# The first tile of every group of edges fetched by SyncE, one transfer per row, in layer one of a graph attention network

**Profiler page.** How to read it: one execution, slowest core, us unless ns; L and a number is a source line. 1 busy time by engine, 2 the same in 40 slices (tenths; PEclk the granted TensorE clock), 3 DMA queues, 4 the chain that set the end, 5 groups by cost and what they waited for, 6 DMA issues and landing times. The chain is left out here.

```text
span 3582.1 us, 34385 instructions
## 1 busy us (share of the span) xinstructions
PE 2048.6 (57%) x7324; PEld 1078.4 (30%) x7325; DVE 2461.9 (69%) x5963; ACT 158.7 (4%) x436; POOL 1908.1 (53%) x2007
## 2 busy tenths in 40 slices
PE   1221115655555555655555656555589234999999
PEld 1211101211112222211122222111135113888887
DVE  9999987776667777766767777766663345555554
ACT  0000002000000000000000000000003000100000
POOL 1410067777777777777777777777731572400000
PEclk6555556787777888777778787877775566999999
DMA  2100021111111111111111111111112114855544
GB/s 91 40 0 0 0 72 28 29 29 29 29 29 29 29 29 29 29 29 29 29 29 29 29 29 29 29 29 29 24 42 67 28 27 126 205 229 231 235 193 187
DMA packets 110722, 217.87 MB, mean 61 GB/s; under 512 B 61810, under 2 KB 65202, under 8 KB 97998
## 3 DMA queue, kind: packets, MB, share of 16 engines
q0 software_dynamic: 64416, 72.05, 11.1%
q1 hardware_dynamic: 44312, 127.39, 9.3%
q10 hardware_dynamic: 1808, 16.64, 1.2%
HBM read 101.20 MB, written 113.26 MB: 60 GB/s over the span
## 5 line engine op out<-in xcount | busy, mean ns | idle before, releaser
L1103 POOL DMA_INDIRECT layer_fetched<-table,layer_rows_now x1792 | 1723.4, 962 | 595.5 <-issue 541.4
L1150 PE MATMUL layer_ps_sum<-layer_onehot,layer_fetched 128*65 128x256 f32 (+1 forms) x3584 | 1168.2, 424 | 262.2 <-DVE layer_onehot L1288 158.0
L1288 DVE SCALAR_TENSOR_TENSOR layer_onehot<-layer_ps_weights,layer_places_now,layer_weights_now 128x256 f32<-128x256 f32 (+1 forms) x1792 | 823.9, 463 | 44.3 <-issue 43.3
L1270 DVE TENSOR_TENSOR graph_acc<-graph_acc,layer_ps_sum 65x256 f32 (+1 forms) x1792 | 711.5, 397 | 33.0 <-PE layer_ps_sum L1150 14.8
L1150 PEld LDWEIGHTS layer_ps_sum<-layer_onehot,layer_fetched 128*65 128x65 f32 x3584 | 401.6, 147 | 1018.6 <-DVE layer_onehot L1288 982.1
L1677 DVE TENSOR_TENSOR dense_results<-dense_ps,dense_fc_b 128x500 f32<-128x500 f32 x400 | 271.3, 678 | 251.4 <-PE dense_ps L1732 251.4
L1732 PE MATMUL dense_ps<-dense_w_high,dense_x_low 128*128 128x500 f32 x800 | 312.2, 390 | 0.1
L1732 PE MATMUL dense_ps<-dense_w_high,dense_x_high 128*128 128x500 f32 x800 | 311.5, 389 | 0.0
L1732 PE MATMUL dense_ps<-dense_w_low,dense_x_high 128*128 128x500 f32 x800 | 311.4, 389 | 0.0
L1129 PE MATMUL layer_ps_scores<-all_ident,layer_fetched 128*64 128x128 f32 (+1 forms) x112 | 29.5, 413 | 481.1 <-DMA layer_fetched<-table,layer_rows_now 481.1
L1200 DVE TENSOR_TENSOR layer_own_loop<-layer_ps_scores,graph_marks 64x256 f32<-64x256 f32 (+1 forms) x30 | 11.9, 398 | 384.3 <-PE layer_ps_scores L1129 384.3
(11 more groups left out here) (295 smaller groups left out, 1682.1 us busy)
## 6 DMA issues: line engine op xcount, KB each, us to landing
out<-dense_results SPq DMA_DIRECT2D x80, 1250.0 KB, 4.4
layer_fetched<-table,layer_rows_now POOLq DMA_INDIRECT x1792, 2.4
dense_raw<-in_L_rec_fc_w ACTq DMA_DIRECT2D x4, 2500.0 KB, 12.4
update_inverse<-inverses POOLq DMA_DIRECT2D x50, 128.0 KB, 2.8
dense_fc_b<-in_L_rec_fc_b ACTq DMA_DIRECT2D x5, 1250.0 KB, 13.0
table<-sort_table SPq DMA_DIRECT2D x1, 3369.1 KB
table<-update_rows SPq DMA_DIRECT2D x25, 134.0 KB, 2.7
sort_nodes<-in_L_rec_service_emb SPq DMA_DIRECT2D x1, 3125.0 KB
```

The source lines that it names most:

```text
L1103: nc.gpsimd.indirect_dma_start(fetched[:, r, :], None, table, bass.IndirectOffsetOnAxis(ap=rows_now[:, r:r + 1], axis=0)).then_inc(landed[ ...
L1150: nc.tensor.matmul(ps_sum[r % SLOTS][0:LOADS, 0:heads * P], fetched[:, half * rows + r, 0:LOADS], onehot[:, r % SLOTS].rearrange("p h c -> ...
L1270: v.tensor_tensor(to, to, ps_sum[q % SLOTS][0:LOADS, 0:heads * P].rearrange("p (h c) -> p h c", h=heads), ALU.add).then_inc(added, 1)
L1288: v.scalar_tensor_tensor(out=onehot[:, r % SLOTS, :, :], in0=lane_close.unsqueeze(1).to_broadcast([P, heads, P]), scalar=places_now[:, r:r ...
```

**Starting point.**

| What | Value |
| --- | --- |
| Time, median of 3 runs | 3583.16 us (3580.51 to 3583.24) |
| Profiled execution, its own time | 3583.83 us |
| Its span in the trace | 3582.1 us |
| VectorE (DVE) busy | 2461.9 us (69%) |
| TensorE (PE) busy | 2048.6 us (57%) |
| GpSimd (POOL) busy | 1908.1 us (53%) |
| Gathers of both layers (L1103) | 1792, busy 1723.4 us, idle before them 595.5 us |

**Task.**

```python
src = jnp.concatenate([edge_index[0], loops])
dst = jnp.concatenate([edge_index[1], loops])
def gat_conv(x, src, dst, W, att_src, att_dst, bias, heads):
    h = (x @ W).reshape(N, heads, Fout)
    a_s = jnp.einsum('nhc,hc->nh', h, att_src)
    a_d = jnp.einsum('nhc,hc->nh', h, att_dst)
    e = jax.nn.leaky_relu(a_s[src] + a_d[dst], NEG_SLOPE)
    m = jax.lax.stop_gradient(jax.ops.segment_max(e, dst, num_segments=N))
    ex = jnp.exp(e - m[dst])
    denom = jax.ops.segment_sum(ex, dst, num_segments=N)
    alpha = ex / (denom[dst] + 1e-16)
    msg = h[src] * alpha[:, :, None]
    out = jax.ops.segment_sum(msg, dst, num_segments=N)
    return out.reshape(N, heads * Fout) + bias
```

**Patch.** SyncE (SP) fetches the first tile of every group in layer one. VectorE copies the row numbers of tile 0 and tile 64 of each block to a tensor of its own, `singles`, which SP stores in DRAM (in front of the stores of the marks). In the loop SP loads the 128 numbers of a group from DRAM into a one-partition tile, loads them 32 at a time into its registers, and issues one transfer of one row (276 bytes) for each. GpSimd issues the other 63 gathers of the group; TensorE waits for both. The store of the granules moves from SP's to ScalarE's (ACT's) queue.

```diff
+singles = tiles_of(room(BLOCKS * P).bitcast(I32))
 def sync_marks(sp):
     sp.wait_ge(rows_ready, len(parts))
+    for half in range(2):
+        sp.dma_start(dram["singles"].rearrange("(b t) e -> t b e", t=2)[half:half + 1],
+                     singles[half * ROWS:half * ROWS + 1, :, :]).then_inc(singles_out, 16)
...
+            dve.wait_ge(step, mine.n - 1)
+            for half in range(2):
+                of = slice(half * ROWS, half * ROWS + 1)
+                mine.did(v.tensor_copy(singles[of, lo:hi, :], row[of, lo:hi, :]))
...
 @block.gpsimd
-    for r in range(half * rows, (half + 1) * rows):
+    for r in range(half * rows + alone, (half + 1) * rows):
         nc.gpsimd.indirect_dma_start(fetched[:, r, :], None, table, ...).then_inc(landed[half], 16)
...
 @block.sync
     meanwhile["sync"](sp)
+    sp.wait_ge(meanwhile["singles_out"], 32)
+    def two_groups(i):
+        for half in range(2):
+            sp.dma_start(single_rows[:, half, :], dram_singles[bass.ds(2 * i + half, 1), :]
+                         ).then_inc(list_in, 16)
+        wait_alone(sp, list_in, 32 * i + 32, sp_passed)
+        for half in range(2):
+            wait_alone(sp, summed, (2 * i + half + 1) * rows, sp_passed)
+            for e in range(0, P, REG_BATCH):
+                _, batch = nc.values_load_multi_w_load_instructions(
+                    single_rows[0:1, half, e:e + REG_BATCH], engines=[mybir.EngineType.SP], ...)
+                for n, at in enumerate(batch):
+                    sp.dma_start(fetched[e + n:e + n + 1, half * rows, :], table[bass.ds(at, 1), :]
+                                 ).then_inc(single_landed[half], 16)
+    each_group(sp, 2, groups_most, always, count, two_groups)
...
 @block.tensor
-    wait_alone(pe, landed[half], (i + 1) * (16 * rows), pe_passed)
+    if alone:
+        wait_alone(pe, single_landed[half], (i + 1) * (16 * P), pe_passed)
+    wait_alone(pe, landed[half], (i + 1) * (16 * (rows - alone)), pe_passed)
```

More of the change, by code:

```diff
@@ L577, in index_tiles @@
     marks_in = m.sem("marks_in")
+    singles_out = m.sem("singles_out")
     def sync(sp):
@@ L648, in marked @@
         eng.wait_ge(marks_in, 16 * 6)
-    return {"sync": sync, "sync_marks": sync_marks, "tensor": tensor, "scalar": scalar, "vector": vector, "marked": marked}
+    return {"sync": sync, "sync_marks": sync_marks, "tensor": tensor, "scalar": scalar, "vector": vector, "marked": marked,
+            "singles_out": singles_out}
 def index_asked(nc, dram, keep):
@@ L828, in sync_keys, with store_packed @@
         sp.dma_start(keys, dram["keys"][1:1 + P * COLS].rearrange("(p c) -> p c", p=P)).then_inc(keys_in, 16)
-    def sync_packed(sp):
-        sp.wait_ge(packed_ready, 1)
-        sp.dma_start(dram["granules"].rearrange("(p g) e -> p (g e)", p=P), packed).then_inc(granules_out, 16)
+    def store_packed(act):
+        act.wait_ge(packed_ready, 1)
+        act.dma_start(dram["granules"].rearrange("(p g) e -> p (g e)", p=P), packed).then_inc(granules_out, 16)
     def gpsimd(pool):
@@ L870, in scalar @@
         nc.scalar.copy(edges, edge).then_inc(converted, 1)
+        store_packed(act)
         act.wait_ge(bounds_ready, 1)
@@ L988, in vector @@
         dve.sem_inc(chosen_ready, 1)
-    return {"sync_keys": sync_keys, "sync_packed": sync_packed, "gpsimd": gpsimd, "fetch": fetch, "tensor": tensor,
+    return {"sync_keys": sync_keys, "gpsimd": gpsimd, "fetch": fetch, "tensor": tensor,
             "scalar": scalar, "vector": vector}
@@ L1027, in each_group, with sum_messages @@
             run(always, most)
-def sum_messages(nc, table, keep, marks, acc, heads, stage, rows, groups_most, always, count=None, meanwhile=None):
+def sum_messages(nc, table, keep, marks, acc, heads, stage, rows, groups_most, always, count=None, meanwhile=None,
+                 dram_singles=None):
     with ExitStack() as stack:
@@ L1089, in sum_messages @@
         added = m.sem("added")
+        alone = 1 if meanwhile else 0
+        if alone:
+            single_rows = m.sbuf("single_rows", [1, 2, P], I32)
+            list_in = m.sem("list_in")
+            single_landed = [m.sem("single_landed_even"), m.sem("single_landed_odd")]
+            sp_passed = m.sem("sp_passed")
         meanwhile = meanwhile(m, ps_sum, rows_now, rows_copied, added) if meanwhile else {}
@@ L1115, in _ @@
                 meanwhile["sync"](sp)
+                sp.wait_ge(meanwhile["singles_out"], 32)
[8 more added lines that the diff above has]
+                            _, batch = nc.values_load_multi_w_load_instructions(
+                                single_rows[0:1, half, e:e + REG_BATCH], engines=[mybir.EngineType.SP], min_val=0,
+                                max_val=NODES, skip_runtime_bounds_check_because="rows are nodes or the one beyond")
+                            for n, at in enumerate(batch):
+                                sp.dma_start(fetched[e + n:e + n + 1, half * rows, :], table[bass.ds(at, 1), :]
+                                             ).then_inc(single_landed[half], 16)
+                each_group(sp, 2, groups_most, always, count, two_groups)
         @block.tensor
@@ L1765, in declare @@
     d["out"] = nc.dram_tensor("out", [BATCH, NODES], F32, kind="ExternalOutput").ap()
-    for name, shape, dt in (("keys", [1 + P * COLS], I32), ("granules", [GRANULES, GRANULE], I32), ("rank_of", [P * P, 1], I32),
+    for name, shape, dt in (("keys", [1 + P * COLS], I32), ("singles", [GROUPS, P], I32), ("granules", [GRANULES, GRANULE], I32), ("rank_of", [P * P, 1], I32),
                             ("table1", [LOOP_PARTS * P, ROW1], F32),
@@ L1812, in sync @@
                         index["sync_marks"](sp)
-                        choose["sync_packed"](sp)
                     def tensor(pe):
@@ L1827, in meanwhile @@
                     return {"sync": sync, "gpsimd": choose["gpsimd"], "fetch": choose["fetch"], "tensor": tensor,
-                            "scalar": scalar, "vector": vector}
+                            "scalar": scalar, "vector": vector, "singles_out": index["singles_out"]}
                 sum_messages(nc, dram["table1"], keep, keep["marks"], acc, HEADS1, "layer1", ROWS, GROUPS, GROUPS,
-                             meanwhile=meanwhile)
+                             meanwhile=meanwhile, dram_singles=dram["singles"])
                 update_nodes(nc, dram, keep, acc)
```

**Predicted.** The prediction took GpSimd's issuing of gathers to bound layer one's loop. From 3583 us it took off 32 us for 26 gathers of 1.248 us and added 1 us for the prologue: 3552 us, range 3543 to 3690 us.

**Effect.** The edit saved 0.85% of the run time.

The changed kernel takes 3551.57 us (median of 4 runs, 3551.05 to 3555.12) against 3583.20 us before (4 runs, 3580.51 to 3583.94). The ratio is 0.9915, with a 95% interval of 0.9898 to 0.9932: 31.6 us, 0.9% faster. The profiled execution took 3555.12 us (span 3553.4 us).

A forecast was written before the change was run, and what follows sets the result against it.

The forecast's parts named there:

- one gather in 64 leaves the engine that sets the pace: Layer one's loop on GpSimd: one gather of 1.248 us less in each of 26 groups saves 32.4 us.
- The sums do not hinder a shorter group: TensorE in layer one: work on a group takes some 65 us and is hidden, with 14 us to spare.
- 128 rows fit on SyncE: SyncE in layer one: 0.45 us per row, about 60 us per group with the list's load, under GpSimd's 78.6 us.
- The way to the other side: SyncE in layer one: back-to-back transfers at 0.72 us per row bound the loop, 320 us more; chance of slower overall 0.27.
- The milder loss: GpSimd in layer one: gathers 20 ns slower beside the row transfers give back 33 us; no separate chance given.
- The prologue: Before the loop: VectorE's copies and the store, beside a first group GpSimd takes 80 us to fetch, counted as 1 us.

**Why the prediction was right.**

The forecast was 3552 us, between 3543 and 3690 us; the kernel takes 3551.57 us, 31.6 us less than before. The mechanism was right as well as the number. The agreement to half a microsecond is partly luck, since single runs of the kernel lie 4 us apart and the forecast counted 1 us for additions whose cost no run can tell from nothing.

- **The main cause: one gather in 64 leaves the engine that sets the pace.** The forecast was that GpSimd bounds the loop of layer one, with a gather every 1.248 us, so that 26 gathers fewer give 32.4 us, all on the path. The trace shows the loop over 32.4 us earlier with the pace unchanged (802 gathers in 1000 us, 801 before), and a group takes 78.7 us where it took 79.9 us. With the gathers left out and nothing put in their place, 24 fewer in all (the sums then use old rows), the kernel took 3553.7 us where 3553 us was worked out. With the gathers kept and everything else of the change added, it took 3584.8 us against 3582.6 us, ratio 1.0005 (0.9996 to 1.0015). The gain is the removal alone.
- **The sums do not hinder a shorter group.** The forecast gave TensorE's and VectorE's work on a group about 65 us of 79.9 us, with 14 us to spare. TensorE still waits for the gathered rows in every group, 13.9 us where it was 15.0 us: the shorter group came out of this wait.
- **128 rows fit on SyncE: right, with an issue priced well by two errors that cancel.** The forecast was 0.40 us for an issue and 0.05 us for loading a number, 0.45 us per row, 60 us per group and 18 us to spare. A row cost about 0.475 us: 32 transfers in a row take 13.03 us, which is (13.03 - 0.22) / 31 = 0.413 us from one to the next, and a load of 32 numbers 2.12 us, 0.066 us each. In the 0.413 us the issue itself is 218 ns, not the 332 ns of the dense layer's large stores, so the sum had 114 ns too much; but 413 - 218 - 37 - 29 = 129 ns lie between the recorded instructions, which it had left out. That 0.40 us was so near to 0.413 us is luck. SyncE's group is about 63 us, 3 us over the forecast, and it waits 15.3 us per group for the buffer.
- **The way to the other side was real, with its step in another place.** It was that SyncE, with 0.60 us for a small issue and 0.72 us per row, needs 92 us per group and the time becomes 3903 us, a time that the forecast's own range left out. No issue of a row here took over 0.27 us. But with 64 more row transfers per group, to a tile that nobody reads, 192 in all, SyncE took 94.1 us and the kernel 3954 us, with TensorE waiting for SyncE's rows alone. The reserve ends at 160 rows: with those SyncE took 78.9 us beside GpSimd's 78.6 us, and the kernel 3556.7 us. The 0.60 us were read from the load of a weight matrix of 32 KB at the start of the kernel, which was a poor measure for a transfer of 276 bytes.
- **The milder loss, gathers slowed by the row transfers, did not come.** A gather's mean was 944 ns and its spacing 1.248 us with and without the 3,328 row transfers. The Trainium skill, page "DMA: Bandwidth & Descriptors", section "Issuing engines are not separate DMA queues", says that DMAs of all issuing engines run on the same 16 DMA engines, and that issuing from several saves only the time on the sequencer. The trace agrees with the second: the time of issuing was the bound here, 1.248 us per gather on GpSimd, and it is what was saved. The DMA engines had room: they were busy for 15% of a stretch of the loop before. They show 17 to 18% in the changed kernel, but 15% with all 64 gathers and the same row transfers, and 15 to 16% with 160 rows, so the rise belongs to the one profiled execution, the slowest of its four.
- **The prologue**: 1 us was counted. The first gather started at 469.96 us against 470.10 us, and between 469.72 and 471.40 us in the three other kernels with the same additions; what the additions cost in all, 2.2 us by the medians, can't be told from nothing.

**What to carry to other kernels.**

Where one engine's issue time sets the pace of a loop, each issue moved off it is worth the time from one issue to the next, here 1.248 us, as long as the engine that takes it over stays under the loop's new period: work out both cycles, the second with the spacing of its instructions and not only their durations. Here one gather of 1.25 us on GpSimd is paid for with 61 us on an idle engine, so that one tile in 64 fits. A second would not, as an estimate from these numbers: two tiles are 256 rows, 122 us against the 77 us that 62 gathers take. And a removal run alone and an addition run alone, which add up to the change, settle the cause of a 0.9% difference better than any reading of the totals.

**What the runs showed that was not expected.**

- A single-row transfer from SyncE costs 218 ns of issue but comes only every 413 ns; 129 ns of that are in no instruction of these rows, and what fills them stays open. It is the same with GpSimd's gathers: 0.944 us of the 1.248 us are in the instruction, and in the other 0.30 us GpSimd waits for nothing that the profile shows.
- A row transfer is exactly 2 DMA packets: with 832 more transfers, those of the kernel with 160 rows per group, queue q1 (SyncE's) had 52,592 packets in place of 50,928, which are 1,664 more. The Trainium skill, page "DMA: Bandwidth & Descriptors", section "Why a DMA increments its semaphore by 16 and not by 1", says that a DMA issued by SyncE runs on one to 16 DMA engines by its shape, that each engine used adds one to the semaphore with its last descriptor, and that the issuing sequencer adds the rest of the 16. Two packets, one for the row and one for the semaphore, fit a transfer on one engine; the runs don't show the engines one by one. These are the rows of q1 in the profile of the changed kernel and in that of the kernel with 160 rows:

```profile
q1 hardware_dynamic: 50928, 127.30, 9.5%
```

```profile
q1 hardware_dynamic: 52592, 127.53, 9.5%
```
